# A masked projection in half chunks of the contraction, the first layer norm's sums on ScalarE and GpSimd, and the residual product first

### Which function is being tuned?

```python
# attn: a dense layer whose weight is masked by 32 x 32 blocks (x: 2 x 4096 x 4096, W, mask: 4096 x 4096)
block_mask = mask.reshape(nb, 32, kb, 32).astype(float32).sum(axis=(1, 3)) > 0
out = einsum('bsk,nk->bsn', x, weight * repeat(repeat(block_mask, 32, 0), 32, 1))
x = layernorm(x + out)
# ffn: a dense layer whose weight is packed as two 4-bit values in a word
w = (unpacked - zero_point) * scale          # 4096 x 4096
x = layernorm(x + einsum('bsi,oi->bso', x, w) + bias)
```

### What was edited?

The weights of the first layer are made, multiplied and used in half chunks (v, sd), where side sd is the first or the second 16 chunks of the contraction; a block mask is made for each pair of v and side, and wbf has four half-chunk slots in place of three whole ones. The loads begin with four mask tiles and four W tiles of side 0, then half of x, then the same for side 1. From v = 4 the order is (2t, 0), (2t+1, 0), (2t, 1), (2t+1, 1). The Gram products are left out; for each h chunk ScalarE takes the squares, GpSimd adds h and the squares into two float32 tiles of 128x1024, and after step 0 of the second stage 16 float32 matmuls with a column of ones sum these over the partitions. In each step the chunks of h that the residual needs come first, the residual has banks of its own, VectorE adds it before the product is complete, and products rotate over four banks. The 4-bit weights have two buffers in place of three. The output is staged and stored in quarters in place of halves. The start of VectorE's program follows the new order of the loads (not shown).

```diff
+WORD = [(v, sd) for sd in range(2) for v in range(4)] + \
+       [(2 * t + i, sd) for t in range(2, NP) for sd in range(2) for i in range(2)]
+WPOS = {u: n for n, u in enumerate(WORD)}
+STEPS = [(t, sd) for sd in range(2) for t in range(2)] + \
+        [(t, sd) for t in range(2, NP) for sd in range(2)]
+SPOS = {u: k for k, u in enumerate(STEPS)}
...
+            load_mask(0)
+            load_mask(1)
+            for n in range(4):
+            for c in range(16):
+            load_mask(2)
+            load_mask(3)
+            for n in range(4, 7):
+                load_w(n)
+            for c in range(16, C):
+                load_x(c)
+            for k in range(4, 2 * NP):
+                load_mask(k)
+                load_w(2 * k)
+                load_w(2 * k + 1)
...
+            def add_chunk(v):
+                e.wait_ge(s_ev, 2 * v + 2)
+                e.wait_ge(s_a1, v + 1)
+                e.tensor_tensor(hsum, hsum, h[:, CS * v: CS * (v + 1)],
+                                ALU.add).then_inc(s_a1, 1)
+                e.wait_ge(s_sq, v + 1)
+                e.wait_ge(s_a2, v)
+                e.tensor_tensor(hsq, hsq, sq[:], ALU.add).then_inc(s_a2, 1)
...
-                R = ps[4 - n % 2]
-                e.wait_ge(s_p, n + 1)
                 if n >= 1:
                     e.wait_ge(s_x2, n)
...
                 e.scalar_tensor_tensor(U, g_sl[k], stat(NMR, tt), b_sl[k],
                                        ALU.mult, ALU.add).then_inc(s_u, 1)
+                e.wait_ge(s_rr, n + 1)
+                e.wait_ge(s_u, n + 1)
+                e.scalar_tensor_tensor(U, ps[4 + n % 2][:, :], stat(RST, tt), U,
+                                       ALU.mult, ALU.add).then_inc(s_t2, 1)
+                e.wait_ge(s_p, n + 1)
+                e.scalar_tensor_tensor(T, ps[n % 4][:, :], 64.0, s_sl[k],
+                                       ALU.mult, ALU.mult).then_inc(s_t1, 1)
                 e.wait_ge(s_t1, n + 1)
-                e.tensor_tensor(T, T, R[:, :], ALU.add).then_inc(s_t2, 1)
                 e.wait_ge(s_t2, n + 1)
-                e.wait_ge(s_u, n + 1)
                 x2 = xa[:, D * tt + HW * ob: D * tt + HW * (ob + 1)]
                 e.scalar_tensor_tensor(x2, T, stat(RST, tt), U,
...
+            for t in range(2, NP):
+                reduce_mask(2 * t)
+                block_mask(2 * t)
+                if t == 2:
+                    evict(1)
+                mult(2 * t, 0)
+                mult(2 * t + 1, 0)
+                reduce_mask(2 * t + 1)
+                block_mask(2 * t + 1)
+                mult(2 * t, 1)
+                mult(2 * t + 1, 1)
...
+            def square(v):
+                e.wait_ge(s_ev, 2 * v + 2)
+                if v >= 1:
+                    e.wait_ge(s_a2, v)
+                e.activation(sq[:], h[:, CS * v: CS * (v + 1)], AF.Square).then_inc(s_sq, 1)
...
+                    for j in range(2):
+                        if tt >= 1:
+                            e.wait_ge(q_out[j], 16 * tt)
+                        e.activation(stg[j], xa[:, D * tt + 1024 * j: D * tt + 1024 * (j + 1)],
+                                     AF.Identity, bias=stat(NMR2, tt),
+                                     scale=stat(RST2, tt)).then_inc(s_fa, 1)
...
+            def half_chunk(v, sd, k):
+                e.wait_ge(s_mul, WPOS[v, sd] + 1)
+                for hf in range(2):
+                    if sd == 0:
+                        e.wait_ge(s_ev, 2 * v + hf - 5)
+                    for i in range(16):
+                        if k is not None and hf == 0 and i == 8:
+                            block_sums(k)
+                        if k is not None and hf == 1 and i == 0:
+                            expand(k)
+                        c = 16 * sd + i
+                        mm = e.matmul(ps[(2 * v + hf) % 6][:, :], wcols(v, c),
+                                      xa[:, SC * c + HW * hf: SC * c + HW * (hf + 1)],
+                                      start=(c == 0), stop=(c == C - 1))
...
+            half_chunk(3, 0, None)
+            half_chunk(3, 1, 4)
+            for t in range(2, NP):
+                half_chunk(2 * t, 0, None)
+                half_chunk(2 * t + 1, 0, 2 * t + 1)
+                half_chunk(2 * t, 1, None)
+                half_chunk(2 * t + 1, 1, 2 * t + 2 if t + 1 < NP else None)
+            def feature_sums():
+                e.wait_ge(s_a1, C + 1)
+                e.wait_ge(s_a2, C)
+                e.wait_ge(s_one, 4)
+                e.wait_ge(s_mul, 60)
+                for i in range(2):
+                    for tt in range(NT):
+                        o = SC * i + 128 * tt
+                        j = NT * i + tt
+                        mm = e.matmul(ps[6][:, j: j + 1], acc[:, o: o + 128], onef[:],
+                                      start=True, stop=True)
+                mm.then_inc(s_sum, 1)
...
+                own = list(range(4 * ob, 4 * ob + 4))
+                order = own + [c for c in range(C) if c // 4 != ob]
+                for ci, c in enumerate(order):
                     if n == 0:
                         e.wait_ge(s_ev, max(62, 2 * c + 2))
                     o = CS * c + TS * tt
                     hw = h[:, o: o + 128]
                     qo = HW * (16 * (c % 2) + c // 2)
-                    mm = e.matmul(ps[n % 3][:, :], hw, qf[ob % 3][:, qo: qo + HW],
-                                  start=(c == 0), stop=(c == C - 1))
-                    if c == C - 1 and ob != 0 and ob != 7:
+                    mm = e.matmul(ps[n % 4][:, :], hw, qf[ob % 2][:, qo: qo + HW],
+                                  start=(ci == 0), stop=(ci == C - 1))
+                    if ci == C - 1:
                         mm.then_inc(s_p, 1)
-                    if c // 4 == ob:
-                        mm = e.matmul(R[:, 128 * (c % 4): 128 * (c % 4 + 1)], hw, ident,
-                                      start=(c % 4 == 0), stop=(c % 4 == 3),
+                    if ci < 4:
+                        mm = e.matmul(ps[4 + n % 2][:, 128 * ci: 128 * (ci + 1)], hw, ident,
+                                      start=(ci == 0), stop=(ci == 3),
                                       skip_group_check=True)
-                        if c == C - 1 and ob == 7:
-                            mm.then_inc(s_p, 1)
-                    if ob == 0:
-                        g = e.matmul(G[:, 0:129], hw, h[:, o: o + 129],
-                                     start=(c == 0), stop=(c == C - 1))
-                        if c == C - 1:
-                            g.then_inc(s_gram, 1)
-                            mm.then_inc(s_p, 1)
-                if ob == 0 and tt == 0:
+                        if ci == 3:
+                            mm.then_inc(s_rr, 1)
+                if n == 0:
                     column_sums(0)
-                if ob < 6 and tt == 3:
+                    feature_sums()
+                if ob < 6 and tt == (5 if ob == 0 else 3):
                     column_sums(ob + 1)
```

More of the change, by code:

```diff
@@ L26 @@
 NB = 8
-TS = 132
+TS = 128
 CS = NT * TS
 NP = 16
-EVEN = list(range(0, C, 2))
-ODD = list(range(1, C, 2))
+HB = 2048
+NSLOT = 4
+WORD = [(v, sd) for sd in range(2) for v in range(4)] + \
[4 more added lines that the diff above has]
+SPOS = {u: k for k, u in enumerate(STEPS)}
 SEQ = [(ob, tt) for ob in range(6) for tt in range(NT)] + \
@@ L133, in build_program @@
         q_sl = [sem("q_sl%d" % i) for i in range(2)]
-        q_out = [sem("q_out%d" % i) for i in range(2)]
+        q_out = [sem("q_out%d" % i) for i in range(4)]
         s_one = sem("s_one")
@@ L142, in build_program @@
         s_mul = sem("s_mul")
+        s_lu = sem("s_lu")
         s_acc = sem("s_acc")
         s_ev = sem("s_ev")
-        s_hone = sem("s_hone")
+        s_sq = sem("s_sq")
+        s_a1 = sem("s_a1")
+        s_a2 = sem("s_a2")
         s_unp = sem("s_unp")
@@ L188, in _, with load_mask @@
         def _(e):
[L189 to L196, removed]
+            def load_mask(k):
+                t, sd = STEPS[k]
+                for i in range(2):
+                    n = 2 * k + i
+                    r0 = 256 * t + 128 * i
+                    if n >= 3:
+                        e.wait_ge(s_red, n - 2)
+                    e.dma_start(out=mring[:, 2048 * (n % 3): 2048 * (n % 3 + 1)],
+                                in_=t_mask.ap()[r0: r0 + 128, 2048 * sd: 2048 * (sd + 1)]
+                                ).then_inc(q_m[n % 3], 16)
             def load_w(n):
@@ L247, in _ @@
             for tt in range(NT):
[L248 to L253, removed]
+                for j in range(2):
+                    e.wait_ge(s_fa, 2 * tt + j + 1)
+                    e.dma_start(out=t_out.ap()[128 * tt: 128 * (tt + 1), 1024 * j: 1024 * (j + 1)],
+                                in_=stg[j]).then_inc(q_out[j], 16)
+                    e.wait_ge(s_fv, 2 * tt + j + 1)
+                    e.dma_start(out=t_out.ap()[128 * tt: 128 * (tt + 1), 1024 * (j + 2): 1024 * (j + 3)],
```

(202 more changed lines are left out.)

143 lines of the change are left out of this document (62 added, 81 removed).

### Where does the old version spend its time?

The page is one execution under the profiler, slowest core; times in us unless marked ns, Lnnn a source line. Parts: engine busy times, 40 slices in busy tenths (PEclk is TensorE's granted clock), DMA queues, the critical chain, the costliest instruction groups (busy, mean ns, idle before and its releaser), DMA issues.

```text
span 1023.9 us, 11948 instructions; the slowest of 8 cores (1015.2 to 1023.9 us)
## 1 busy us (share of the span) xinstructions
PE 928.5 (91%) x4639; PEld 435.9 (43%) x4688; DVE 658.7 (64%) x715; ACT 74.3 (7%) x81; POOL 4.6 (0%) x12
## 2 busy tenths in 40 slices
PE   0077699999999999999997999999999999999994
PEld 0033244444444444444454554444444444444442
DVE  4700577777777777787555757576665658685664
ACT  0065100000000000000000100000000000011212
POOL 0000000000000000000000000000000000000000
PEclk9999799999999999999998999999999999999997
DMA  8999988888888899888823411204140311204334
GB/s 261 325 335 328 344 257 293 302 299 306 301 291 306 296 317 326 295 296 301 178 67 37 43 31 17 27 32 42 31 42 31 37 36 11 32 31 165 165 132 197
DMA packets 30151, 183.33 MB, mean 179 GB/s; under 512 B 3344, under 2 KB 3472, under 8 KB 10640
## 3 DMA queue, kind: packets, MB, share of 16 engines
q1 hardware_dynamic: 28800, 174.08, 49.7%
q0 software_dynamic: 1152, 8.39, 8.3%
q10 hardware_dynamic: 144, 0.10, 0.1%
HBM read 190.94 MB, written 16.78 MB: 203 GB/s over the span
## 4 chain that ended last, share of the span: by engine, by line
PE 80%; DMA 14%; DVE 3%; issue 1%; ACT 1%; SPq 1%; DVEq 0%; ACTq 0%; POOLq 0%
PE ps L624 42%; PE ps L600 34%; DMA h<-xT 5%; DMA mring<-maskn 5%; DMA wring<-wt 2%; DMA mring<-pk 2%; PE ps L629 1%; DVE crbf L276 1%; PE ps L635 1%; PE ps L580 1%; DVE wbf L301 1%; PE ps L564 1%; ACT xa L499 1%; SPq L201 0%; ACT wbf L531 0%
## 5 line engine op out<-in xcount | busy, mean ns | idle before, releaser
L600 PE MATMUL ps<-xa,wbf 128*128 128x512 bf16 x1756 | 386.6, 379 | 1.9
L600 PEld LDWEIGHTS ps<-xa,wbf 128*128 128x128 bf16 x1792 | 173.9, 98 | 206.8
L624 PE MATMUL ps<-mring,h 128*128 128x512 fp8e3 x768 | 189.2, 381 | 6.1 <-DVE wbf L404 6.1
L276 DVE TENSOR_REDUCE crbf<-mring 128x64 bf16<-128x2048 int32 x64 | 145.9, 2284 | 55.0 <-DMA mring<-maskn 54.9
L624 PE MATMUL ps<-wring,h 128*128 128x512 fp8e3 x768 | 172.6, 379 | 0.0
L301 DVE TENSOR_TENSOR wbf<-wring,ps 128x2048 bf16<-128x2048 f32 x62 | 140.4, 2284 | 45.1 <-DMA wring<-wt 25.3
L394 DVE SCALAR_TENSOR_TENSOR wbf<-ps,wring 128x512 f32<-128x512 f32 x64 | 44.2, 690 | 114.1 <-PE ps L624 98.6
L624 PE MATMUL ps<-wbf,h 128*128 128x512 fp8e3 x512 | 114.7, 379 | 0.0
L624 PEld LDWEIGHTS ps<-mring,h 128*128 128x128 bf16 x768 | 74.4, 98 | 90.8 <-issue 6.9
L624 PEld LDWEIGHTS ps<-wring,h 128*128 128x128 bf16 x768 | 74.4, 98 | 88.6
L580 PE MATMUL ps<-xa,wbf 128*128 128x512 bf16 x189 | 47.9, 415 | 30.0 <-ACT xa L499 29.8
(11 more groups left out here) (54 smaller groups left out, 245.9 us busy)
## 6 DMA issues: line engine op xcount, KB each, us to landing
mring<-maskn SPq DMA_DIRECT2D x64, 1024.0 KB, 10.9
wring<-wt SPq DMA_DIRECT2D x64, 1024.0 KB, 11.5
h<-xT SPq DMA_DIRECT2D x32, 512.0 KB, 8.5
out<-wbf SPq DMA_DIRECT2D x16, 1024.0 KB, 5.8
mring<-pk POOLq DMA_DIRECT2D x8, 1024.0 KB, 12.7
wring<-scr SPq DMA_DIRECT2D x8, 256.0 KB, 3.0
wring<-bir SPq DMA_DIRECT2D x8, 256.0 KB, 3.5
wbf<-zpr SPq DMA_DIRECT2D x8, 256.0 KB, 3.9
```

Of the source, the lines that this page charges most:

```text
L276: e.tensor_reduce(crbf[:, o: o + 64], src, AX.X, ALU.add).then_inc(s_red, 1)
L600: mm = e.matmul(ps[k % 6][:, :], wcols(v, c), xa[:, SC * c + HW * hf: SC * c + HW * (hf + 1)], start=(ci == 0), stop=(ci == C - 1))
L624: mm = e.matmul(ps[n % 3][:, :], hw, qf[ob % 3][:, qo: qo + HW], start=(c == 0), stop=(c == C - 1))
```

### How fast was the old version?

| | before |
|---|---|
| time, median of 3 runs (lowest to highest) | 1027.64 us (1026.33 to 1028.24) |
| the profiled execution | 1025.6 us, span 1023.9 us on its slowest core |
| spans of the cores | 1015.2 to 1023.9 us |
| TensorE matmuls, busy | 928.5 us (91%) |
| VectorE busy | 658.7 us (64%) |
| ScalarE busy | 74.3 us (7%) |
| GpSimd busy | 4.6 us |
| HBM | 190.94 MB read, 16.78 MB written |
| chain of waits that ended last | TensorE 80%, DMA 14%, VectorE 3% |

### What was predicted before the run?

Bounds: the loads up to the last pieces of x, then a full TensorE, with 6.1 us of epilogue wait in ob 0. Sum: 1027.6 - 10 + 3 + 3 - 13 - 3 = 1007.6 us; predicted 1007 us, range 996 to 1021 us.

### Faster or slower?

Faster: a run takes 1.8% less time than it did.

The changed kernel took 1009.5 us against 1027.4 us for the kernel before: a ratio of 0.982, with a 95% interval from 0.981 to 0.984, or 18 us less.

A forecast was written before the change was run, and what follows sets the result against it.

The forecast's parts named there:

- The Gram products: In ob 0: the 256 products go, at some 0.08 us each, so 21 us, and most of the 6 us wait.
- The start: Loads up to the last piece of x: 34 MB fall to 31 MB, the pass ends near 107 us, 12 us earlier.
- the change of stages: End of the first stage: the 4-bit tile is asked for later than before and unpacked late, 3 us lost.
- the tighter chain: First stage: reduction, block mask and multiplication per half chunk, under 1 us to spare in places, 3 us lost over 14 rounds.
- The new sums: In ob 0: float32 sums and the wait for GpSimd's last two additions cost about 12 us; net 13 us won.
- The wait for the masks of chunk 4: Behind the pass over x: 2 us given back of the 12 us won at the start.
- The end: Last epilogue: one VectorE operation of 0.68 us and more leaves, smaller stores land sooner, 3 us won.
- The way to slower: GpSimd's 64 additions slow VectorE's reductions and multiplications, adding some 24 us, about 1032 us; slower by over 0.2% given 0.09.

### Why was the prediction right?

It forecast 1007 us, and 1009.5 us was measured. The start, the first norm's sums and the change of stages each went the way that was forecast, and for the reason given. But the close number is in part luck: the late 4-bit tile cost 7.8 us more than was forecast, and the start, the tighter chain and the steps of ob 0 gave back 5 us of that. Inside ob 0 two sizes were far off and cancelled. (ob 0 is the first block of outputs of the second stage, eight steps of TensorE; the pass over x is the stretch in which TensorE follows the arrival of x.)

- **Main cause: the Gram products.** Taking these 256 products, which made the first norm's sums, off TensorE is what made the kernel faster. In the kernel before, with 248 of the 256 products left out and nothing else changed, the time fell by 12.5 us of the 18; put back into the changed kernel, 256 such products cost 14.5 us. The prediction gave them 21 us at 0.08 us each; their spacing in the trace is 0.058 us, which makes 15 us. The 0.08 came from dividing what the large matmuls leave of ob 0's 80.9 us by its 294 small ones. That is 0.09 us with the 6.1 us wait left in and 0.07 us without it, so part of the wait was priced as products, and the sum then took most of the wait off once more. The wait did go in the changed kernel, but not through the products: with 248 of them left out of the kernel before it stayed, at 8.6 us. Which other edit ended it was not tested.
- **The new sums.** The prediction set 12 us for the float32 matmuls and a wait for GpSimd's last two additions. The matmuls took 3.6 us, and the last addition ended at 533.7 us, just as TensorE was done with step 0 (533.8 us): no wait. That it was done only then is owed to a slow step 0, 9.1 us where the step took 7.2 us without a wait before it. Net, the eight steps of ob 0 fell from 81.1 to 65.9 us, 15 us, where 13 was forecast.
- **The start.** Forecast: the pass over x ends 12 us earlier, at 107 us, because 31 MB in place of 34 are loaded up to the last piece of x. Measured: 108.6 us, from 119.8; 3 MB at the 316 GB/s of the start are 10 us. Two runs show the cause. With x in one piece, so that TensorE started at 56 us and not at 37, the pass still ended at 108.7 us and the time was the same, 1008.0 us. With the three MB put back ahead of the last four pieces it ended at 121.0 us and the kernel took 1019.8 us. About 2.4 us of that are slower matmuls behind a 9.9 us wait (granted clock 0.64), which the prediction did not count. The wait for the masks of chunk 4, forecast at 2 us, was 1.35 us.
- **The tighter chain of half chunks.** Half chunks mean a reduction, a block mask and a multiplication for each half, with little to spare. Forecast: 3 us lost over 14 rounds. Measured: none. TensorE was busy 403.9 of 405.3 us there, and the 1.35 us for chunk 4 are the whole rest; VectorE waited for TensorE's block-mask matmuls twice in each of the 28 halves, and TensorE for VectorE only that once.
- **The change of stages.** This is the step that was mis-sized most: 3 us forecast for the late 4-bit tile, 10.8 us measured on the slowest core. The tile takes the place of a mask tile in SBUF and can only be loaded when the last masks are reduced. In the kernel before it was issued 35 us ahead of step 0 (488.7 and 523.9 us); with half chunks the last reduction comes later, and the issue stood 17 us ahead of TensorE's last matmul of the stage (496.6 and 513.9 us), while landing takes 18 us and unpacking with what follows it 9.8 us. The landing is not what got worse: in the kernel before it took 19.6 us on the slowest core, and only the lead was long enough. Two things made it later than the masks demand. With the load issued ahead of GpSimd's last additions the kernel took 1006.0 us; with the six loads of scale, bias and zero point held back as well 1003.2 us, and the wait was 4.7 us. The prediction said that the tile would be asked for later and unpacked late, but did not set the landing time and the unpacking against the lead that is left, nor did it name GpSimd's additions or the small loads. That the rest of the wait comes from the later masks and from VectorE unpacking before it evicts is read from the trace, not tested.
- **The end.** With one VectorE operation fewer in the last epilogue (the work that turns the last product into output) and smaller stores, 3 us forecast, 2.1 us measured behind the last matmul.
- **The way to slower** that the prediction named, GpSimd's additions slowing VectorE, did not happen: reductions took 2.279 us (2.284 before), multiplications 2.284 us. The Trainium skill, page "SBUF — State Buffer", section "Who interferes with whom", says that on this chip a reduction never contends with GpSimd for their shared port pair. The trace agrees for the reductions: 2.279 us beside GpSimd's 133 us of work in the stage.

So the start's 11.2 us went into the change of stages (10.8 + 1.2 us), and what was left is the products and 2 us at the end.

### What carries over to other kernels?

Where a pass follows the arrival of data and is slower than TensorE could run, its end is set by the bytes queued ahead of the last piece, and an earlier first matmul earns nothing; count MB, not start times. Before work is moved in time, look at what frees the buffer of the next stage: a load that may only go when the last user of its buffer is done needs its landing time and its unpacking ahead of the switch, and is best issued ahead of other work on its engine and with other loads held back. Price a small instruction by the spacing of its neighbours in the timeline, not by dividing a stretch that also holds waits.

### What did the runs show of the hardware?

One VectorE operation ran into GpSimd. The first of eight equal operations fell beside GpSimd's last additions, and the view of its line in the changed kernel (min/median/max in ns) shows it:

```profile
L384 DVE TENSOR_SCALAR wbf<-wbf x8: 409/410/1509, 525.6 to 896.2; 128x512 f32<-128x512 f32 x8
```

It took 1.51 us where the other seven took 0.41 us, and in the kernel before the slowest of the eight took 0.43 us. The GpSimd addition that began at 524.74 us ran until 526.86 us, and the operation ended only behind it. The Trainium skill, page "SBUF — State Buffer", section "🔬 SBUF: two separate sides", describes an exclusive lock on the port pair that the two share: of a GpSimd operation and a VectorE operation in a two-port mode, the one that starts first holds it for its whole instruction, and the other waits. The trace agrees with that for this one operation, and so do both runs with the tile issued early (1.51 and 1.50 us). Here it cost nothing, since VectorE's next operation waited another 7.8 us for TensorE.

The six loads of 256 KB, of which the first took 3 to 4 us each in the kernel before, landed in 14.7 to 17.7 us beside the 4-bit tile on the slowest core. The Trainium skill, page "DMA: Bandwidth & Descriptors", section "🔬 SWDGE vs HWDGE vs iDMA", says that a DMA engine takes turns between its queues. The runs fit it: with the small loads held back the tile landed in 12.8 to 16.1 us in place of 13.6 to 18.0 us, and the small loads, then without the tile beside them, in 4 to 8 us. What share of the landing time this turn-taking makes was not measured; in the kernel before the tile took 19.3 to 20.0 us without them.

After the 10.8 us without a matmul the first products of step 0 were recorded with 0.58 to 0.63 us in place of 0.38 us. The granted clock was 0.50, that is 1.2 of 2.4 GHz, in the first 2.1 us of the step, 0.70 in the next 3.3 us and 1.00 behind them, and the step took 9.1 us; in the kernel before with 248 Gram products left out, where no wait stands ahead of it, it took 7.2 us at 1.00. So this wait cost some 1.9 us more than its length. After the shorter wait of 4.7 us the step still took 8.8 us, at a granted clock of 0.81.
